# Two graph layers on one core: row writes moved to GpSimd's queue, late columns moved back in the load order, last rows of the output on a second queue

### What does this kernel compute?

```
x = _layernorm(x + _L0_gnn_ref(x, adj, pairs, Wq, bq, Wk, bk))   # x: 1354 x 512
x = _layernorm(x + _L1_gnn_ref(x, adj, W, b))                    # adj: 1354 x 1354, zeros and ones

def _L0_gnn_ref(...):      # 8 heads, 10000 pairs
    scores.at[:, sub, obj].set(att); scores = where(adj == 0, -inf, scores); scores[:, i, i] = 1e-07
    return (softmax(scores, axis=2).sum(axis=0) / HEADS) @ inst_feature

def _L1_gnn_ref(...):
    return relu((adj @ features) @ W.T + b)
```

### What was edited?

The right-hand columns of adjacency tiles 0 and 1 are loaded behind tile 6 into a buffer of their own (`rest`) and both cast by VectorE; the sums over the tiles go in the order `SUM_ORDER`. SyncE waits for the last adjacency tile before it issues the loads of the pairs, the bits and the constants; it then issues all loads of `low_bits` in one go. The row writes into `zrows` are issued by GpSimd, between its subtractions. TensorE's hits begin at step 8 in place of 12. One `out_tile` moves from ahead of the loop over the outputs into it. The last ten rows of the output are stored from ScalarE's queue.

```diff
-CLOSE_UP = (3, 5, 7)
-FILTER_AT = [12 + (3 * j) // 2 for j in range(UN)]
-SUMS_AT = 51
+CLOSE_UP = (3, 5)
+FILTER_AT = [8 + (3 * j) // 2 for j in range(UN)]
+SUMS_AT = 47
+SUM_ORDER = (3, 4, 5, 6, 7, 8, 0, 1, 9, 10)
...
+        rest = [square[:, t * (N - G1 * P):(t + 1) * (N - G1 * P)] for t in range(2)]
...
                 if k == 4:
                     sp.wait_ge(a16_act, 2)
-                    sp.wait_ge(a16_ok, 3)
-                if k == 5:
-                    sp.wait_ge(a16_act, 3)
+                if 5 <= k <= 6:
+                    sp.wait_ge(a16_ok, k - 4)
                 if k >= 7:
-                    sp.wait_ge(a16_act, k - 3)
+                    sp.wait_ge(a16_act, k - 4)
...
                 tile(k, 0, N, adj_in[k % STAGES])
-                if k == 2:
-                    tile(1, G1 * P, N, adj_in[1])
-                    tile(0, G1 * P, N, adj_in[0])
                 if k == 6:
+                    for t in range(2):
+                        sp.dma_start(rest[t], adjT[t * P:(t + 1) * P, G1 * P:N]).then_inc(adj_first_in[2 * t], 16)
                     sp.dma_start(pc_i, pairs_c).then_inc(pairs_c_in, 16)
+            sp.wait_ge(adj_in[(KT - 1) % STAGES], adj_count(KT - 1))
             sp.dma_start(pair_i[:, :], pairs.rearrange("(p c) t -> p (c t)", p=FP)).then_inc(pairs_in, 16)
...
-            objects(0)
-            objects(1)
+            for n in range(len(OBJECTS)):
+                objects(n)
+            for n in range(len(OBJECTS)):
+                subjects(n)
             sp.wait_ge(coef_ok, 1)
...
-            for i in range(KT):
-                sp.wait_ge(zrow_ok, i + 1)
-                for r0, r1 in pieces(i):
-                    sp.dma_start(zrows[i * P + r0:i * P + r1, 0:ZDEG], z[r0:r1, i % ZB, 0:ZDEG]).then_inc(zrow_out[i % ZB], 16)
-                if i < 2:
-                    objects(2 + i)
-                elif i < 6:
-                    subjects(i - 2)
...
-                for r0, r1 in pieces(i):
-                    sp.dma_start(out[i * P + r0:i * P + r1, :], y[r0:r1, i % 3, :]).then_inc(out_done[i % 3], 16)
+                r = min(krows(i), P if i < KT - 1 else KCUT)
+                sp.dma_start(out[i * P:i * P + r, :], y[0:r, i % 3, :]).then_inc(out_done[i % 3], 16)
...
-            for i in range(KT):
-                r = krows(i)
-                pool.wait_ge(x2_hi, i + 1)
-                g.tensor_tensor(x216[0:r, 1, i, :], x2[0:r, i, :], x216[0:r, 0, i, :], ALU.subtract).then_inc(x2_lo, 1)
+            for i in range(KT + 1):
+                if i < KT:
+                    pool.wait_ge(zrow_ok, i + 1)
+                    for r0, r1 in pieces(i):
+                        g.dma_start(zrows[i * P + r0:i * P + r1, 0:ZDEG], z[r0:r1, i % ZB, 0:ZDEG]).then_inc(zrow_out[i % ZB], 16)
+                if i >= 1:
+                    r = krows(i - 1)
+                    pool.wait_ge(x2_hi, i)
+                    g.tensor_tensor(x216[0:r, 1, i - 1, :], x2[0:r, i - 1, :], x216[0:r, 0, i - 1, :],
+                                    ALU.subtract).then_inc(x2_lo, 1)
...
-            act.wait_ge(adj_in[1], adj_count(1))
-            cast(1, G1 * P, N)
...
+            act.wait_ge(bias_ok, KT)
+            act.dma_start(out[(KT - 1) * P + KCUT:N, :], y[KCUT:KREM, (KT - 1) % 3, :]).then_inc(out_done[(KT - 1) % 3], 16)
...
-            dve.wait_ge(adj_in[0], adj_count(0))
-            cast(0, G1 * P, N)
             for k in range(3, KT):
                 low_x(k)
-                if k == 3:
-                    sum_adj(1)
-                sum_adj(k - 1)
+                if k >= 4:
+                    sum_adj(k - 4 if k < 10 else 8)
+                if k == 8:
+                    for t in range(2):
+                        dve.wait_ge(adj_first_in[2 * t], 32)
+                        cast(t, G1 * P, N)
+                if k == 9:
+                    sum_adj(6)
+                    sum_adj(7)
...
             out_tile(2)
-            out_tile(3)
...
-            tile = 4
+            tile = 3
```

More of the change, by code:

```diff
@@ L835, in adj_count @@
         def adj_count(k):
-            return arrived(range(k % STAGES, k + 1, STAGES))
+            return arrived(range(k % STAGES if k % STAGES >= 2 else k % STAGES + STAGES, k + 1, STAGES))
         def again_count(k):
             mine = [t for t in REREAD if REREAD[t] == REREAD[k]]
-            return arrived(range(REREAD[k], KT, STAGES)) + arrived(mine[:mine.index(k) + 1])
+            return adj_count(max(range(REREAD[k], KT, STAGES))) + arrived(mine[:mine.index(k) + 1])
         @block.sync
@@ L889, in subjects @@
                 if n == 0:
-                    sp.wait_ge(a16_act, KT)
+                    sp.wait_ge(a16_act, KT - 1)
                     sp.wait_ge(adj_same, len(SEEN_FIRST))
@@ L893, in subjects @@
                 e0, e1 = OBJECTS[n]
-                sp.dma_start(sub_low[:, e0:e1], low_bits[0:1, e0:e1].to_broadcast([P, e1 - e0])).then_inc(low_in[n], 16)
-            objects(0)
-            objects(1)
+                sp.dma_start(sub_low[:, e0:e1], low_bits[0:1, e0:e1].to_broadcast([P, e1 - e0])).then_inc(pairs_c_in, 16)
+            for n in range(len(OBJECTS)):
+                objects(n)
+            for n in range(len(OBJECTS)):
+                subjects(n)
             sp.wait_ge(coef_ok, 1)
@@ L1056, in _ @@
             act.wait_ge(adj_in[1], adj_count(9))
+            act.wait_ge(a16_ok, 4)
             check_adj(9, adj32[1], 0)
@@ L1238, in _, with sum_adj @@
             low_x(0)
-            def sum_adj(k):
+            def sum_adj(n):
+                k = SUM_ORDER[n]
                 r = krows(k)
[L1242 to L1246, removed]
+                dve.wait_ge(a16_ok, 2 if n < 6 else 4)
+                dve.wait_ge(a16_act, max(k, 3))
+                if n:
+                    dve.wait_ge(sum_ok, n)
+                v.tensor_tensor(a_sum[0:r, :], a_sum[0:r, :] if n else a16[0:r, 2, :], a16[0:r, k, :],
                                 ALU.add).then_inc(sum_ok, 1)
             def cast(k, c0, c1):
-                v.tensor_copy(a16[:, k, c0:c1], adj32[k][:, c0:c1]).then_inc(a16_ok, 1)
+                v.tensor_copy(a16[:, k, c0:c1], rest[k] if c0 else adj32[k][:, c0:c1]).then_inc(a16_ok, 1)
             def same_adj(k, source, junk, done):
@@ L1279, in _ @@
                     v.tensor_copy(pc_low, pc_i).then_inc(low_ok, 1)
-            sum_adj(KT - 1)
+            sum_adj(9)
             def off_diagonal():
@@ L1302, in hits @@
             def hits(j):
-                dve.wait_ge(low_in[CHUNK[j]], 32)
+                dve.wait_ge(pairs_c_in, 16 + 16 * len(OBJECTS))
                 dve.wait_ge(hit_ps, j + 1)
@@ L1616, in _ @@
                 else:
-                    pe.wait_ge(a16_act, k + 1)
+                    pe.wait_ge(a16_act, k)
                 pe.wait_ge(x_lo, k + 1)
@@ L1633, in hash_rows @@
                 last.then_inc(hash_ps, 1)
-            pe.wait_ge(a16_ok, 3)
+            pe.wait_ge(a16_ok, 4)
             for i in range(G1, KT):
```

### What did one profiled run look like?

The page is one execution under the profiler, slowest core; times in us unless marked ns, Lnnn a source line. Parts: engine busy times, 40 slices in busy tenths (PEclk is TensorE's granted clock), DMA queues, the critical chain, the costliest instruction groups (busy, mean ns, idle before and its releaser), DMA issues.

```text
span 180.8 us, 2713 instructions
## 1 busy us (share of the span) xinstructions
PE 166.5 (92%) x940; PEld 83.9 (46%) x940; DVE 122.4 (68%) x323; ACT 97.5 (54%) x161; POOL 50.8 (28%) x59
## 2 busy tenths in 40 slices
PE   7896899799999988999999999999999999999950
PEld 2342344344544534455655444696545344444540
DVE  2359888559848998887994659222888513499991
ACT  5325684844944759999982371103232153358851
POOL 0000000000633456882387207000000022546620
PEclk9999999999999999999999999999999999999997
DMA  5999999575999627994799104600000000033343
GB/s 152 342 402 341 380 403 258 144 237 104 216 406 372 232 98 168 405 324 129 222 346 281 44 4 120 209 1 4 0 0 2 0 0 4 0 116 116 116 170 106
DMA packets 14245, 31.53 MB, mean 174 GB/s; under 512 B 4119, under 2 KB 4575, under 8 KB 14228
## 3 DMA queue, kind: packets, MB, share of 16 engines
q1 hardware_dynamic: 13588, 29.83, 49.7%
q0 software_dynamic: 640, 1.49, 3.0%
HBM read 25.70 MB, written 5.61 MB: 173 GB/s over the span
## 4 chain that ended last, share of the span: by engine, by line
PE 51%; DVE 23%; DMA 16%; ACT 3%; issue 3%; SPq 2%; DVEq 0%
PE f_psum L1651 24%; DMA f_stage<-in_adjT 12%; PE f_psum L1779 10%; DVE f_st L1344 6%; DMA zrows<-f_z 4%; PE f_psum L1747 4%; DVE f_z L1370 3%; PE f_psum L1588 3%; DVE f_z L1560 3%; PE f_psum L1685 3%; PE f_psum L1677 2%; DVE f_scratch L1300 2%; PE f_psum L1806 1%; ACT f_a L1032 1%; DVE f_z L1346 1%
## 5 line engine op out<-in xcount | busy, mean ns | idle before, releaser
L1588 PE MATMUL f_psum<-f_x_agg,f_a 128*128 128x512 f16 (+3 forms) x242 | 53.7, 380 | 4.0 <-ACT f_a L1032 3.3
L1651 PE MATMUL f_psum<-f_a,f_x 128*128 128x512 f16 (+3 forms) x264 | 56.0, 354 | 0.0
L1588 PEld LDWEIGHTS f_psum<-f_x_agg,f_a 128*128 128x128 f16 (+3 forms) x242 | 23.4, 99 | 33.6 <-ACT f_a L1032 5.7
L1651 PEld LDWEIGHTS f_psum<-f_a,f_x 128*128 128x128 f16 (+1 forms) x264 | 25.1, 97 | 20.9 <-issue 0.9
L962 POOL TENSOR_TENSOR f_x<-f_x 128x512 f16<-128x512 f32 (+1 forms) x11 | 12.7, 1157 | 58.3 <-ACT f_x L1076 58.3
L1779 PE MATMUL f_psum<-f_w,f_x_agg 128*128 128x512 f16 x120 | 27.4, 379 | 0.0
L1011 POOL TENSOR_TENSOR f_x<-f_x,f_scratch 128x512 f32<-128x512 f32 (+1 forms) x11 | 13.9, 1268 | 45.6 <-ACT f_scratch L1171 45.6
L1032 ACT ACTIVATE f_a<-f_stage 128x1354 f16<-128x1354 f32 (+3 forms) x11 | 12.4, 1126 | 11.2 <-DMA f_stage<-in_adjT 11.2
L1779 PEld LDWEIGHTS f_psum<-f_w,f_x_agg 128*128 128x128 f16 x120 | 11.7, 98 | 13.7
L1305 DVE SCALAR_TENSOR_TENSOR f_scratch<-f_stage,f_c,f_psum 128x400 f16<-128x400 f16 x25 | 14.8, 629 | 2.5 <-PE f_psum L1677 2.5
L1344 DVE BATCH_NORM_STATS2 f_st<-f_z 128x6 f32<-128x512 f32 (+1 forms) x21 | 14.6, 694 | 0.7
(11 more groups left out here) (244 smaller groups left out, 213.6 us busy)
## 6 DMA issues: line engine op xcount, KB each, us to landing
f_stage<-in_adjT SPq DMA_DIRECT2D x8, 677.0 KB, 7.9
f_x_agg<-in_adjT SPq DMA_DIRECT2D x4, 677.0 KB, 5.8
zrows<-f_z SPq DMA_DIRECT2D x10, 257.5 KB, 3.8
f_x<-in_x SPq DMA_DIRECT2D x10, 256.0 KB, 7.3
out<-f_stage SPq DMA_DIRECT2D x10, 256.0 KB, 2.0
f_scratch<-low_bits SPq DMA_DIRECT2D x3, 600.0 KB, 5.4
f_stage<-low_bits SPq DMA_DIRECT2D x3, 600.0 KB, 7.7
f_shared<-in_wT SPq DMA_DIRECT2D x1, 1024.0 KB, 6.2
```

The source lines that it names most:

```text
L1588: last = mm(psum[0:m, L0_BANK[i], :], a16[0:r, k, i * P:i * P + m], x16[0:r, h, k, :], start=(k == 0 and h == 0), stop=(k == KT - 1 and h ...
L1651: last = mm(psum[:, A_BANK[n % 6], 0:w], x216[0:r, h, k, t * P:(t + 1) * P], a16[0:r, k, c0:c0 + w], start=(k == 0 and h == 0), stop=(k == ...
```

### How fast was the old version?

| | us |
|---|---|
| median of 3 runs | 182.59 |
| lowest and highest run | 180.43, 182.65 |
| the profiled execution's own time | 182.73 |
| its span in the trace | 180.8 |
| TensorE busy | 166.5 (92%) |
| VectorE busy | 122.4 (68%) |
| ScalarE busy | 97.5 (54%) |
| GpSimd busy | 50.8 (28%) |
| hardware queue's packets, share of 16 DMA engines' span | 49.7% |

### What did the forecast say?

TensorE was taken to bound the kernel almost everywhere; 0.8 + 1.2 + 0.6 + 0.4 = 3.0 us were to bring 182.59 to 179.6 us, 8 times in 10 between 176.8 and 182.4.

### Did it help?

The kernel now needs 2.8% more time.

The changed kernel takes 187.10 us (median of four runs, 186.03 to 187.78) against 182.62 us for the kernel before (four runs, 180.43 to 183.48): 1.028 times the time, with a 95% interval of 1.017 to 1.039. It is slower, and the time lies above the range that was forecast.

What follows compares the result with a forecast made beforehand.

Steps and rivals of the forecast that it cites:

- TensorE bounds the kernel, so only its idle gaps can be won: Almost everywhere in the kernel: only TensorE's idle gaps and the tail can be won; its matmul total stays.
- First half of layer one: TensorE's 1.28 us idle for tile 9's cast: tiles 9 and 10 about 2 us sooner, 0.8 us won.
- With the rows on GpSimd's queue VectorE keeps up: End of layer one: TensorE's idle of 0.50 and 1.10 us; 1.2 us won together with hits at step 8.
- Starting the hits at step 8 gives a little back: End of layer one: hits begun at step 8 give some idle time back, within the 1.2 us won.
- Tail: Behind TensorE's end: one output tile less ahead of the loop, so VectorE is no longer behind; 0.6 us.
- One store fewer on SyncE: End of the kernel: one fewer of SyncE's twelve stores saves about 0.4 us.
- The rival, that GpSimd's issuing holds up its subtractions: Layer two: eleven row writes delay `x2` low parts, TensorE waits; 185.5 us; slower by over 2% given 0.06.

### Why was the prediction wrong?

**The main cause.** VectorE makes the `z` tiles of layer one in a ring of four buffers, and a buffer is free again only when its row has landed in `zrows`. The change made the rows land late in two ways: it issued them on GpSimd's queue, and it sent all loads of the low bits (5000 KB) ahead of them, with the load of w (1024 KB) at 50.9 us instead of 69.0 right among them. From 42 to 48 us the DMA engines were 1.02 busy instead of 0.62. These are the windows of that stretch, before and after (the last number but one is the DMA share), and then the ten full row writes with their median us from issue to landing, before and after:

```profile
42.00:48.00 6.00, 6.00 (x30) 2.68 (x28) 5.66 (x16) 4.43 (x8) 2.18 (x2) 1.00 0.62 110
...
42.00:48.00 6.00, 6.00 (x38) 3.04 (x37) 3.93 (x13) 5.21 (x9) 3.98 (x5) 1.00 1.02 395
...
zrows<-f_z SPq DMA_DIRECT2D x10, 257.5 KB, 3.8
...
zrows<-f_z POOLq DMA_DIRECT2D x10, 257.5 KB, 6.6
```

Row 0, issued at 42.70 us, gave its buffer back at 49.80; before the change row 0, issued at 43.53, had given it back by 47.22. Row 3, which can only leave when tile 4 is made, went out at 52.09 us. The last `z` tile came at 67.42 us instead of 65.43, though TensorE had ended layer one 1.1 us sooner, and TensorE waited 4.47 us for it instead of 0.50. With the row writes on SyncE, the loads spread and the hits at step 12 again the kernel took 182.03 us against 182.34 for the kernel before beside it, and the loss was gone. With the clock kept up in both by matmuls set into the wait, late rows took 186.53 us (1.0275 times the kernel before on the same chip) and timely ones 182.53 (1.0024 times): about 4 us.

How much of this is the queue and how much the loads is shown less firmly. From the issue of row 0 until VectorE took its buffer again passed at most 3.7 to 4.2 us in five traces with SyncE's queue and spread loads, 5.7 and 6.4 us in two with GpSimd's queue and spread loads, and 6.5 to 7.1 us in four with GpSimd's queue and packed loads. So the queue is the larger part of one write's delay. In the last `z`, one trace each, spreading the loads brought it from 67.42 to 65.75 us, and SyncE's queue from there to 64.56. In time, the queue alone is not settled: the kernel before with only that changed took 182.98, 184.01, 187.95 and 188.18 us. Packed loads with the rows on SyncE were not run.

**The second cause.** In the changed kernel TensorE runs at 1.2 GHz for some 6 us behind the wait (granted clock 0.50 from about 67.5 to 74.3 us; it starts work at 68.31). With the rows and loads restored and the hits at step 8, TensorE idled 1.59 and then 1.10 us, the clock fell, and the kernel took 184.69 us; six matmuls in that wait kept the clock at 2.4 GHz and it took 182.53. In the changed kernel itself filling the wait kept the clock up too, but brought only 187.10 to 186.53 us; in that trace the last `z` came 1.1 us later still, and how much this hides is open. The same step 8 put into the kernel before idled TensorE 1.07 and 1.10 us, the clock held, and the time was 182.74. The Trainium skill, "TensorE: Matmul & The Clock Gate", section "What's actually happening", says that this clock follows how busy TensorE has been of late and names two states, 1.2 and 2.4 GHz. The traces agree: the granted clock is 0.50 or 1.00, apart from the stretches in which it changes.

Step by step:

- *TensorE bounds the kernel, so only its idle gaps can be won.* That held, but it was read one way only: the gaps could also grow.
- *First half of layer one, 0.8 us won, by a shorter wait for the cast of adjacency tile 9.* The size was about right, the place was not. TensorE began the second half 1.1 us sooner, but the wait for tile 9 grew from 1.28 to 1.53 us. What shrank were the waits ahead of it (0.60, 1.54 and 0.49 us, now 0.28 and 0.94), which the forecast had not counted, so the size was partly luck. In eight traces with the late columns and the held-back loads the second half began at 36.9 us on average, in three without them at 37.9. With GpSimd's queue none of it reached the last `z`, which is timed by row writes: with spread loads it came at 65.55 us where the second half began at 38.08, and at 65.75 where it began at 36.54. With SyncE's queue some of it did, but no gain in time could be measured.
- *With the rows on GpSimd's queue VectorE keeps up, and with the hits at step 8 1.2 us are won.* This is the step that failed. The forecast put the wait of the `z` buffers down to the order in SyncE's queue and gave the landing of a write on the other queue no time of its own; it took 6.6 us instead of 3.8, and VectorE's last `z` came 2.0 us later instead of sooner. The Trainium skill, "DMA: Bandwidth & Descriptors", section "Issuing engines are not separate DMA queues", says that transfers issued by different engines end on the same 16 DMA engines and interleave. The trace agrees in that row 0 needed 7.1 us while the loads kept the engines 1.02 busy. But the traces also show a part that belongs to GpSimd's queue itself: with the loads spread and the engines 0.55 busy, row 0 still needed 6.4 us. Nor did the prediction put a time on the loads that the change packs beside the rows, though the diff showed them.
- *Starting the hits at step 8 gives a little back.* It gave nothing. In the kernel before it alone left the time where it was (1.0042 times, 0.9985 to 1.0098). With late rows it takes four matmuls (0.85 us) from ahead of the wait and so makes the wait longer.
- *Tail, 0.6 us.* Right: from TensorE's end to the last output tile it took 2.25 us instead of 2.87, and VectorE took up the last half tile 0.04 us after TensorE's end instead of 0.68.
- *One store fewer on SyncE, 0.4 us.* Missed: from the last output tile to the end it took 4.06 us instead of 3.76. In the eight traces with the ten rows on ScalarE's queue it was 3.88 to 4.06 us, in the three without 3.76 to 3.91, so nothing was saved.
- *The rival, that GpSimd's issuing holds up its subtractions.* The time was near (185.5 us against 187.10), the mechanism was not it: the list of TensorE's waits after the change has no wait for the low parts of `x2`, but has the 4.47 us for `z`. What came late was the landing of the writes; issuing one took 0.6 us.

The longest waits of TensorE in the kernel after (who waited for whom, us in total, times, longest):

```profile
PE f_psum L1683 <- DVE f_z L1376: 4.5, 1, 4.5
PE f_psum L1594 <- ACT f_a L1032: 2.5, 2, 1.5
```

### What carries over to other kernels?

Before a transfer that frees a buffer is moved to another queue, ask how long a transfer takes to land on that queue and what else moves on the DMA engines in that time; in this kernel the queue and 5000 KB of loads sent ahead of the rows made the last `z` 2 to 3 us later. A gap in TensorE's work is to be priced with what can follow it: here two gaps of 1.6 and 1.1 us cost another 2.2 us by the clock, and six matmuls whose result nobody reads, set into the gap, bought that back. A gain at the start of a stage is worth nothing where the stage's end is timed by something else; look for what times the end.

### What did the runs show of the hardware beyond the forecast?

A 257.5 KB write of a row into `zrows` took a median of 3.6 to 3.9 us from issue to landing on SyncE's queue in five traces, 5.7 us on GpSimd's in two with the same spread loads, and 6.6 to 6.9 us on GpSimd's in four with packed loads.

The granted clock fell in traces where TensorE idled 4.47, 4.52, 3.45 and 3.42 us, and in one with 1.59 and 1.10 us close together. It did not with 1.07 and 1.10 us, nor with 0.50 and 1.10 us, nor with 1.73 and 1.10 us behind 18 matmuls set into the wait. So the length of the gaps alone does not tell whether it falls. Where it fell it did so inside the wait in four traces, 0.3 to 1.1 us before TensorE's next matmul, and in the fifth 0.8 us after work had begun again. It stayed down for 6.8 us in four of them and for 10.2 us in one.

One program could go either way: four executions of the kernel before with the rows on GpSimd's queue showed a mean granted clock of 0.996, 0.996, 0.972 and 0.970 and took 182.98, 184.01, 188.18 and 187.95 us. The kernel before itself, unchanged, had a mean clock of 0.972 to 0.978 in three of the 46 executions that ran beside the experiments (184.71 to 186.63 us). Why one run fell and another did not was only seen, not tested.
